# The first attention layer of a two-layer transformer block: values product turned, 1/sum as a power on GpSimd, residual through TensorE

## The chip, the cores and the metric

One Trainium2 chip, all 8 cores, one launch. Each core runs the same program on inputs that are rolled so that its own two batches come first. The metric is the device time of the slowest core, in microseconds (us). Engines are named as in the profile: PE is TensorE (PEld its weight loads), DVE is VectorE, ACT is ScalarE, POOL is GpSimd, SP is SyncE, which issues most loads.

## What is computed

Two layers of cross attention and feed-forward, of which the change touches the first attention alone. Each core computes it for all 16 batches, because the feed-forward layer behind it scales by a maximum over everything.

```python
x = x + _L0_xattn_ref(_layernorm(x), ctx_1024, mask_fk0, Wq, bq, Wk, bk, Wv, bv, Wo, bo)
# _L0_xattn_ref, 16 heads of 16, 64 keys, 512 queries a batch:
score = jnp.einsum('bhqd,bhkd->bhqk', q, k) / jnp.sqrt(jnp.float32(K))
score = score * mask
score = jnp.where(score == 0, jnp.float32(-1000000000.0), score)
align = jax.nn.softmax(score, axis=-1)
ctx = jnp.einsum('bhqk,bhkd->bhqd', align, v)
return ctx.transpose(0, 2, 1, 3).reshape(B, -1, D) @ Wo + bo
x = x + _L0_ffn_ref(_layernorm(x), ...)      # then a second attention and a mixture of experts
```

A score whose product with the mask is exactly 0 is replaced by -1e9, so those keys drop out of the softmax.

## The kernel before

`first_attention` (L174) goes through 64 tiles of 128 queries in 32 steps of two tiles (PAIR), numbered u. It is a software pipeline written out by hand: in the loop over n every engine does the piece of step u = n - lag for each stage, with the lags HT 1 (transposing the normalised rows), QP 2 (query projection), SC 4 (scores, mask, maximum, exponential), PT 5 (transposing the probabilities, product with the values), OT 6 (heads turned back) and OUT 7 (output projection, residual). What an engine does in one n stands in the order of its block, and each engine keeps to that order; semaphores tie the engines together.

In one n, VectorE masks and fills the two tiles (L640, L644), adds the residual of step n - OUT between them (L698), finds the two maxima (L651), divides by the sums of the probabilities (a reciprocal of 16 sums a row, L656, and a product, L660, both for each tile), makes the low f16 part of the heads (L708), of the queries (L715) and of the normalised rows (L721), and takes the statistics of the finished rows (L741). GpSimd adds the fill to the scores (L323, two), subtracts the maximum (L327, two), and adds the output bias to the rows of x (L330). TensorE computes scores (L369), the output projection (L426), transposes of the probabilities (L383) and of the heads (L438), the query projection (L455), transposes of the normalised rows (L467), and the product of probabilities and values (L395): there the transposed probabilities are the weights, 128 columns of f32, and the values of a pair of heads move, 34 columns, of which two are ones and give the sums. ScalarE copies the transposed probabilities out (L523), makes high f16 parts (L553, L563, L534), exponentials (L527), and normalises rows (L578); in steps 4 to 15 of n it also spreads the keys over the heads (L503).

Fill and scores are separate tensors: DVE writes to `fill` a -1e9 where the masked score is 0, and GpSimd adds it. At the start DVE scales the biases (L672), which SP loads behind the first rows of x, ahead of the statistics of the first two batches (L626).

## Time and profile before

| | us |
|---|---|
| median of 3 runs (lowest, highest) | 994.78 (994.66, 997.38) |
| the profiled execution | 999.23 |
| its span, slowest core | 997.5 |
| busy: PE / DVE / ACT / POOL | 773.8 / 826.8 / 557.2 / 437.7 |

The span runs from the first to the last instruction of the slowest core, which is core 7. Busy times count an operation from start to end, so pipelined neighbours overlap a little, and an operation that is held up counts as busy while it waits for its data path. In the views by time, a row gives start, duration, engine, line, operation, tiles and form; xN means that N instructions in a row were merged; the bracket at the end gives the idle time of the engine before it and who ended it. PEclk is the granted TensorE clock as a share of 2.4 GHz.

### The profile page before, as it was taken

The page shows a single profiled execution, that of the slowest core. Times are in us where ns is not written, and L with a number is a line of the kernel's source. Part 1 is how long each engine was busy: PE and PEld are TensorE (multiplying, and loading weights), DVE is VectorE, ACT ScalarE, POOL GpSimd, SP SyncE. Part 2 cuts the span into 40 slices and gives each one's busy share as a digit, 9 for nine tenths or more (in the row PEclk, how much of TensorE's full clock was granted, in tenths as well). Part 3 has the DMA queues.
Part 4 walks back from the last instruction along what each step waited for, and adds up shares of the span by engine and source line. Part 5 has one row for each costly group of instructions (what it writes and reads, how often), then busy time and mean ns, then how long its engine had stood idle before and what let it go on. Part 6 is the DMA issues. An engine that isn't in the chain of part 4 may idle for free. (4 is left out here: it accounts for less than half of the span.)

```text
span 997.5 us, 15960 instructions; the slowest of 8 cores (982.7 to 997.5 us)
## 1 busy us (share of the span) xinstructions
PE 773.8 (78%) x5800; PEld 562.1 (56%) x5800; DVE 826.8 (83%) x1463; ACT 557.2 (56%) x830; POOL 437.7 (44%) x283
## 2 busy tenths in 40 slices
PE   3969898999999999891566666645847696799995
PEld 1658687888888888781232232324416383455663
DVE  5758897899999999956999999992758765878885
ACT  4455563666656666431687888873834462334341
POOL 1347475788888888855899400001005102000000
PEclk8757786899999999976798999986988597999998
DMA  8700000010000000005222100000004100011101
GB/s 232 209 4 7 4 6 7 27 28 7 7 9 7 7 7 7 1 1 155 81 78 76 43 1 1 1 0 22 1 8 123 48 1 1 16 49 49 48 17 43
DMA packets 36790, 35.84 MB, mean 36 GB/s; under 512 B 12258, under 2 KB 33124, under 8 KB 36708
## 3 DMA queue, kind: packets, MB, share of 16 engines
q1 hardware_dynamic: 36516, 34.25, 11.6%
q8 instruction: 49, 0.80, 0.3%
q0 software_dynamic: 192, 0.52, 0.2%
q14 instruction: 33, 0.27, 0.1%
HBM read 24.28 MB, written 10.49 MB: 35 GB/s over the span
## 5 line engine op out<-in xcount | busy, mean ns | idle before, releaser
L323 POOL TENSOR_TENSOR first_probs<-first_probs,wide 128x1024 f32<-128x1024 f32 x64 | 150.8, 2356 | 120.2 <-DVE wide L644 120.2
L1019 PE MATMUL psum<-w_gu,ffn_in_h 128*128 128x512 f16 x384 | 98.4, 396 | 62.0 <-ACT ffn_in_h L1103 44.9
L395 PE MATMUL psum<-first_vbd,first_probs_t 128*128 128x34 f32 x1024 | 133.4, 289 | 4.4 <-DVE wide L660 4.4
L395 PEld LDWEIGHTS psum<-first_vbd,first_probs_t 128*128 128x128 f32 x1024 | 133.1, 210 | 4.9 <-issue 4.9
L327 POOL TENSOR_TENSOR first_probs<-first_probs,first_row_max 128x1024 f32<-128x1024 f32 x64 | 120.4, 1901 | 5.5 <-DVE first_row_max L651 5.5
L1113 ACT ACTIVATE ffn_x<-psum 128x1536 f16<-128x1536 f32 x64 | 94.5, 1477 | 25.0 <-DVE ffn_in_fold L1243 21.4
L527 ACT ACTIVATE first_probs<-first_probs 128x1024 f32<-128x1024 f32 x64 | 67.4, 1058 | 63.3 <-POOL first_probs L327 62.8
L1019 PEld LDWEIGHTS psum<-w_gu,ffn_in_h 128*128 128x128 f16 x384 | 33.9, 101 | 118.3 <-ACT ffn_in_h L1103 52.4
L1728 PE MATMUL psum<-res 128*128 128x512 f16 x408 | 97.0, 389 | 1.5 <-DVE wide L2049 1.5
L640 DVE TENSOR_TENSOR first_probs<-psum,first_mask 128x1024 f32<-128x1024 f32 x64 | 77.8, 1216 | 10.9 <-PE psum L369 10.7
L523 ACT COPY first_probs_t<-psum 128x512 f32<-128x512 f32 x128 | 68.4, 584 | 23.2 <-PE psum L383 23.1
L651 DVE TENSOR_REDUCE first_row_max<-first_probs 128x16 f32<-128x1024 f32 x64 | 77.6, 1212 | 4.0 <-POOL first_probs L323 1.3
L383 PE MATMUL psum<-ident,first_probs 128*128 128x128 f32 x512 | 73.9, 292 | 8.7 <-ACT first_probs_t L523 6.2
L940 POOL TENSOR_SCALAR res<-res,rstd,shift 128x256 f32<-128x256 f32 x64 | 77.9, 1231 | 0.0
L534 ACT ACTIVATE first_q_parts<-psum,query_bias 128x256 f16<-128x256 f32 x64 | 26.8, 471 | 83.8 <-PE psum L455 83.8
L383 PEld LDWEIGHTS psum<-ident,first_probs 128*128 128x128 f32 x512 | 61.8, 150 | 18.1 <-issue 16.8
L369 PE MATMUL psum<-wide,first_q_parts 64*128 64x256 f16 x768 | 58.6, 291 | 17.1 <-DVE first_probs L640 13.3
L1728 PEld LDWEIGHTS psum<-res 128*128 128x128 f16 x408 | 40.6, 100 | 45.4 <-issue 6.4
L1243 DVE TENSOR_TENSOR ffn_in_fold<-ffn_in_fold 128x1536 f16<-128x1536 f16 (+2 forms) x96 | 64.0, 691 | 0.1
L426 PE MATMUL psum<-wo,wide 128*128 128x256 f16 x384 | 53.1, 294 | 10.1 <-issue 8.7
L644 DVE TENSOR_SCALAR wide<-first_probs 128x1024 f32<-128x1024 f32 x64 | 57.5, 899 | 2.2
L1243 DVE TENSOR_TENSOR ffn_in_fold<-ffn_x 128x3072 f16<-128x3072 f16 x32 | 56.8, 1776 | 0.0
(308 smaller groups left out, 1599.3 us busy)
## 6 DMA issues: line engine op xcount, KB each, us to landing
res<-x SPq DMA_DIRECT2D x16, 512.0 KB, 8.7
h_spill<-res SPq DMA_DIRECT2D x32, 256.0 KB, 2.2
res<-expert_cols SPq DMA_DIRECT2D x17, 384.0 KB, 3.3
first_mask<-mask SPq DMA_DIRECT2D x32, 64.0 KB, 3.1
wide<-ctx_T SPq DMA_DIRECT2D x2, 512.0 KB, 3.9
x_spill<-res SPq DMA_DIRECT2D x2, 512.0 KB, 3.9
wide<-x_spill SPq DMA_DIRECT2D x2, 512.0 KB, 6.7
out<-wide SPq DMA_DIRECT2D x8, 128.0 KB, 1.9
```

The lines of the kernel that those rows point to most:

```text
L323: nc.gpsimd.tensor_tensor(v, v, fill[:, t], ALU.add).then_inc(s["filled"], 1)
L327: nc.gpsimd.tensor_tensor(v, v, bc(row_max[:, u % 2, t], 2, KEYS), ALU.subtract).then_inc(s["shifted"], 1)
L383: last = nc.tensor.transpose(ps_p[:, a], pair, g.ident32[:, :])
L395: last = nc.tensor.matmul(ps_v[:, 2 * pair:2 * pair + 2, :].rearrange("p h c -> p (h c)"), probs_t[:, t, a], vbd[:, tile // TPB, pair], st ...
L523: nc.scalar.copy(probs_t[:, t, pairs], ps_p[:, pairs]).then_inc(s["p_t_out"], 1)
L640: nc.vector.tensor_tensor(v, ps_s[:, :, :], bc(mask[:, u % MASKS, t], 1, HEADS), ALU.mult).then_inc(s["masked"], 1)
L651: nc.vector.tensor_reduce(row_max[:, u % 2, t], probs[:, u % 2, t], AX.X, ALU.max).then_inc(s["max"], 1)
L940: last = nc.gpsimd.tensor_scalar(g.res[:, u, :], g.res[:, u, :], g.rstd[:, u:u + 1], g.shift[:, u:u + 1], ALU.mult, ALU.add)
L1019: last = nc.tensor.matmul(g.psum[:, 3 * j + b, :], h16[:, n % 2, k, j, :], w_gu[:, 0, k, S * b:S * (b + 1)], start=(k == 0), stop=(k == KC ...
L1113: nc.scalar.activation(x[:, n % 2, j, GATE:UP + 1, :].rearrange("p m n -> p (m n)"), banks, ACT.Abs, scale=1.0 / WS)
L1243: nc.vector.tensor_tensor(folds[level - 1][:, :, :], of[:, :, 0:half], of[:, :, half:2 * half], ALU.max).then_inc(s[f"fold{level}"], 1)
L1728: last = nc.tensor.matmul(ps[:, 2 * (u % 2) + q, :], w[:, x % WBUF, a, at:at + INTER], h_t[:, b, k, c * S:(c + 1) * S], start=(k == 0 and ...
```

## The change

The product with the values is turned round: `vbd` (32 columns for a pair of heads, without the columns of ones) is now the weight, and the transposed probabilities of both tiles move, 256 columns of f32. A second set of products with `ones_pair` as weights gives each head's sum, on 16 rows each. Both land in PSUM in the layout that the output projection wants, so the transposes of the heads (L438) go. ScalarE copies the sums to `inverse` in SBUF, GpSimd raises them to the power -1 there, and VectorE multiplies once per step (`normalise`). The high part of the heads is made from that product, the low part on GpSimd instead of VectorE. The fill becomes one VectorE operation in place: scores are scaled by -1e-9 times the softmax scale, then (v == 0) - v, so that a dropped score becomes 1, minimum takes the place of maximum, and the exponential scales back; GpSimd's two additions go. The residual enters the output projection as a product of the rows with 64 times the identity, and ScalarE writes the rows back with scale 1/64. The output projection has lag 8 instead of 7. At the start, ScalarE issues the three loads of biases in place of SP, and VectorE takes the first statistics ahead of scaling them.

```diff
-    HT, QP, SC, PT, OT, OUT = 1, 2, 4, 5, 6, 7
+    HT, QP, SC, PT, OT, OUT = 1, 2, 4, 5, 6, 8
     SCALE = 0.25 / (WS * WS)
+    SHARP = -ABSENT
...
-        vbd = st.sb("vbd", [P, B, PAIRS, 2 * VC], F32)
+        vbd = st.sb("vbd", [P, B, PAIRS, 2 * HD], F32)
+        ones_pair = st.sb("ones_pair", [P, 2 * HD], F32)
+        ident_ws = st.sb("ident_ws", [P, P], F32)
...
-                sp.dma_start(key_bias[:, :], io["L0_xattn_bk"].rearrange("(k p) -> p k", p=P), allow_slow_non_contiguous=True).then_inc(loaded["columns"], 16)
...
-                for n in range(SC, N + SC):
-                    u = n - SC
+                for n in range(SC, N + OT):
+                    if live(n, OT):
+                        u = n - OT
+                        pool.wait_ge(s["sums"], u + 1)
+                        nc.gpsimd.tensor_tensor(inverse[:, :, :], inverse[:, :, :], bc(minus_one[:, :], 1, KC).to_broadcast([P, KC, COLS]), ALU.pow).then_inc(s["recip"], 1)
                     for t in range(PAIR):
-                        v = probs[:, u % 2, t]
-                        pool.wait_ge(s["fill"], PAIR * u + t + 1)
-                        nc.gpsimd.tensor_tensor(v, v, fill[:, t], ALU.add).then_inc(s["filled"], 1)
-                    for t in range(PAIR):
-                        v = probs[:, u % 2, t]
-                        pool.wait_ge(s["max"], PAIR * u + t + 1)
-                        nc.gpsimd.tensor_tensor(v, v, bc(row_max[:, u % 2, t], 2, KEYS), ALU.subtract).then_inc(s["shifted"], 1)
-                    pool.wait_ge(s["normed"], u + 1)
-                    rows = g.res[:, PAIR * u:PAIR * (u + 1), :]
-                    nc.gpsimd.tensor_tensor(rows, rows, bc(bias[:, :], 1, PAIR), ALU.add).then_inc(s["biased"], 1)
+                        if live(n, SC):
+                            u = n - SC
+                            v = probs[:, u % 2, t]
+                            pool.wait_ge(s["max"], PAIR * u + t + 1)
+                            nc.gpsimd.tensor_tensor(v, bc(row_max[:, u % 2, t], 2, KEYS), v, ALU.subtract).then_inc(s["shifted"], 1)
+                    if live(n, OT):
+                        u = n - OT
+                        pool.wait_ge(s["o_hi"], u + 1)
+                        nc.gpsimd.tensor_tensor(o_parts[:, u % 2, 1], heads_out[:, u % 2], o_parts[:, u % 2, 0], ALU.subtract).then_inc(s["o_lo"], 1)
+                    if live(n, SC):
+                        u = n - SC
+                        pool.wait_ge(s["normed"], u + 1)
+                        rows = g.res[:, PAIR * u:PAIR * (u + 1), :]
+                        nc.gpsimd.tensor_tensor(rows, rows, bc(bias[:, :], 1, PAIR), ALU.add).then_inc(s["biased"], 1)
...
-                def weigh(u, t):
-                    tile = PAIR * u + t
-                    pe.wait_ge(s["p_t_out"], 2 * tile + 2)
-                    if tile:
-                        pe.wait_ge(s["heads"], tile)
+                def weigh(u):
+                    pe.wait_ge(s["p_t_out"], 2 * PAIR * (u + 1))
+                    if u:
+                        pe.wait_ge(s["heads"], u)
                     else:
                         pe.wait_ge(s["v_stored"], B // VB)
-                    for a in range(PAIRS):
-                        pair = PAIR_AT[a]
-                        last = nc.tensor.matmul(ps_v[:, 2 * pair:2 * pair + 2, :].rearrange("p h c -> p (h c)"),
-                                                probs_t[:, t, a], vbd[:, tile // TPB, pair], start=True, stop=True)
+                    for m in range(KC):
+                        for bank in (ps_d, ps_o):
+                            for j in range(PAIRS // KC):
+                                pair, rows = PAIRS // KC * m + j, slice(2 * HD * j, 2 * HD * (j + 1))
+                                left = ones_pair[:, :] if bank is ps_d else vbd[:, PAIR * u // TPB, pair]
+                                last = nc.tensor.matmul(bank[rows, m, :], left, probs_t[:, :, PAIR_AT.index(pair), :], start=True, stop=True)
                     last.then_inc(s["av"], 1)
...
+                        pe.wait_ge(s["biased"], u + 1)
                         for t in range(PAIR):
+                            nc.tensor.matmul(ps_y[:, t], ident_ws[:, :], g.res[:, PAIR * u + t, :], start=True, stop=False)
                             for k in range(KC):
                                 for i, (a, b) in enumerate(PASSES):
                                     last = nc.tensor.matmul(ps_y[:, t], o_parts[:, u % 2, a, k, P * t:P * (t + 1)], wo[:, b, k],
-                                                            start=(k == 0 and i == 0), stop=(k == KC - 1 and i == 2))
+                                                            start=False, stop=(k == KC - 1 and i == 2))
...
-                    if live(n, OT):
-                        u = n - OT
-                        pe.wait_ge(s["heads"], PAIR * (u + 1))
-                        if u:
-                            pe.wait_ge(s["o_lo"], u)
-                        for t in range(PAIR):
-                            for k in range(KC):
-                                last = nc.tensor.transpose(ps_o[:, k, P * t:P * (t + 1)], heads_out[:, u % 2, t, P * k:P * (k + 1)], g.ident32[:, :])
-                        last.then_inc(s["o_t"], 1)
...
-                        weigh(n - PT, 0)
...
-                        weigh(n - PT, 1)
+                        weigh(n - PT)
...
+                act.dma_start(key_bias[:, :], io["L0_xattn_bk"].rearrange("(k p) -> p k", p=P), allow_slow_non_contiguous=True).then_inc(loaded["columns"], 16)
...
+                        act.wait_ge(s["av"], u + 1)
+                        if u:
+                            act.wait_ge(s["heads"], u)
+                        nc.scalar.copy(inverse[:, :, :], ps_d[:, :, :]).then_inc(s["sums"], 1)
+                    if live(n, OUT):
+                        u = n - OUT
+                        act.wait_ge(s["projected"], u + 1)
+                        nc.scalar.activation(g.res[:, PAIR * u:PAIR * (u + 1), :], ps_y[:, :, :], ACT.Copy, scale=1.0 / WS).then_inc(s["residual"], 1)
...
-                    nc.vector.tensor_tensor(v, ps_s[:, :, :], bc(mask[:, u % MASKS, t], 1, HEADS), ALU.mult).then_inc(s["masked"], 1)
+                    nc.vector.scalar_tensor_tensor(v, ps_s[:, :, :], -SCALE / ABSENT, bc(mask[:, u % MASKS, t], 1, HEADS), ALU.mult,
+                                                   ALU.mult).then_inc(s["masked"], 1)
                     dve.wait_ge(s["masked"], tile + 1)
-                    if u:
-                        dve.wait_ge(s["filled"], tile - 1)
-                    nc.vector.tensor_scalar(fill[:, t], v, 0.0, ABSENT / SCALE, ALU.is_equal, ALU.mult).then_inc(s["fill"], 1)
+                    nc.vector.scalar_tensor_tensor(v, v, 0.0, v, ALU.is_equal, ALU.subtract).then_inc(s["fill"], 1)
 
                 def largest(u, t):
                     tile = PAIR * u + t
-                    dve.wait_ge(s["filled"], tile + 1)
+                    dve.wait_ge(s["fill"], tile + 1)
                     if u >= 2:
                         dve.wait_ge(s["shifted"], tile - 2 * PAIR + 1)
-                    nc.vector.tensor_reduce(row_max[:, u % 2, t], probs[:, u % 2, t], AX.X, ALU.max).then_inc(s["max"], 1)
-
-                def normalise(u, t):
-                    tile = PAIR * u + t
-                    dve.wait_ge(s["av"], tile + 1)
-                    nc.vector.reciprocal(row_sum[:, t], ps_v[:, :, HD]).then_inc(s["recip"], 1)
-                    dve.wait_ge(s["recip"], tile + 1)
+                    nc.vector.tensor_reduce(row_max[:, u % 2, t], probs[:, u % 2, t], AX.X, ALU.min).then_inc(s["max"], 1)
+
+                def normalise(u):
+                    dve.wait_ge(s["recip"], u + 1)
                     if u >= 2:
-                        dve.wait_ge(s["o_t"], u - 1)
-                    nc.vector.tensor_tensor(heads_out[:, u % 2, t].rearrange("p (h d) -> p h d", d=HD), ps_v[:, :, 0:HD],
-                                            bc(row_sum[:, t], 2, HD), ALU.mult).then_inc(s["heads"], 1)
+                        dve.wait_ge(s["o_lo"], u - 1)
+                    nc.vector.tensor_tensor(heads_out[:, u % 2], ps_o[:, :, :], inverse[:, :, :], ALU.mult).then_inc(s["heads"], 1)
...
+                nc.vector.tensor_scalar(ident_ws[:, :], g.ident32[:, :], WS, None, ALU.mult)
...
+                for tile in range(STATS[0].stop):
+                    last = measure(tile)
                 dve.wait_ge(loaded["columns"], 32)
...
-                    if live(n, OUT):
-                        u = n - OUT
-                        dve.wait_ge(s["projected"], u + 1)
-                        dve.wait_ge(s["biased"], u + 1)
-                        rows = g.res[:, PAIR * u:PAIR * (u + 1), :]
-                        nc.vector.scalar_tensor_tensor(rows, ps_y[:, :, :], 1.0 / WS, rows, ALU.mult, ALU.add).then_inc(s["residual"], 1)
                     if live(n, SC):
                         mask_and_fill(n - SC, 1)
+                    if live(n, OT):
+                        normalise(n - OT)
                     if live(n, SC):
                         largest(n - SC, 0)
-                    if live(n, PT):
-                        normalise(n - PT, 0)
-                    if live(n, OT):
-                        u = n - OT
-                        dve.wait_ge(s["o_hi"], u + 1)
-                        nc.vector.tensor_tensor(o_parts[:, u % 2, 1], ps_o[:, :, :], o_parts[:, u % 2, 0], ALU.subtract).then_inc(s["o_lo"], 1)
...
-                    if live(n, PT):
-                        normalise(n - PT, 1)
```

What GpSimd has in its queue for one n in the middle of the loop, before:

```order
L323 TENSOR_TENSOR first_probs<-first_probs,wide 128x1024 x2
L327 TENSOR_TENSOR first_probs<-first_probs,first_row_max 128x1024 x2
L330 TENSOR_TENSOR res<-res,first_bias 128x512
L323 TENSOR_TENSOR first_probs<-first_probs,wide 128x1024 x2
L327 TENSOR_TENSOR first_probs<-first_probs,first_row_max 128x1024 x2
```

and after, with the semaphores that each waits for:

```order
L325 TENSOR_TENSOR wide<-wide,first_minus_one 128x512 [waits first_sums]
L331 TENSOR_TENSOR first_probs<-first_row_max,first_probs 128x1024 [waits first_max] x2
L335 TENSOR_TENSOR wide<-wide 128x512 [waits first_o_hi]
L340 TENSOR_TENSOR res<-res,first_bias 128x512 [waits first_normed]
L325 TENSOR_TENSOR wide<-wide,first_minus_one 128x512 [waits first_sums]
```

The two additions are gone; the power (L325, `inverse` lies in `wide`) stands ahead of the subtractions, and the heads' low part (L335) between them and the bias.

What VectorE has for one n in the middle of the loop, before:

```order
L640 TENSOR_TENSOR first_probs<-psum,first_mask 128x1024
L644 TENSOR_SCALAR wide<-first_probs 128x1024
L698 SCALAR_TENSOR_TENSOR res<-psum,res 128x512
L640 TENSOR_TENSOR first_probs<-psum,first_mask 128x1024
L644 TENSOR_SCALAR wide<-first_probs 128x1024
L651 TENSOR_REDUCE first_row_max<-first_probs 128x16
L656 RECIPROCAL first_row_sum<-psum 128x16
L660 TENSOR_TENSOR wide<-psum,first_row_sum 128x256
L708 TENSOR_TENSOR wide<-psum,wide 128x512
L651 TENSOR_REDUCE first_row_max<-first_probs 128x16
```

and after:

```order
L657 SCALAR_TENSOR_TENSOR first_probs<-psum,first_mask 128x1024
L660 SCALAR_TENSOR_TENSOR first_probs<-first_probs 128x1024
L657 SCALAR_TENSOR_TENSOR first_probs<-psum,first_mask 128x1024
L660 SCALAR_TENSOR_TENSOR first_probs<-first_probs 128x1024
L673 TENSOR_TENSOR wide<-psum,wide 128x512
L667 TENSOR_REDUCE first_row_max<-first_probs 128x16 x2
```

The product with 1/sum (L673) now stands ahead of both maxima, and the residual, the reciprocals and the heads' low part are gone from this queue; what follows (query and row low parts, statistics) is as before, without the second normalisation.

## Rows read from the trace of the kernel before

**Rows 1.** The page: its first line.

```profile
span 997.5 us, 15960 instructions; the slowest of 8 cores (982.7 to 997.5 us)
```

**Rows 2.** Line L698 (residual): durations min/median/max, starts; then VectorE by time.

```profile
L698 DVE SCALAR_TENSOR_TENSOR res<-psum,res x32: 676/683/693, 89.9 to 454.8; 128x512 f32<-128x512 f32 x32
...
204.61 0.68 DVE L698 SCALAR_TENSOR_TENSOR res<-psum,res 128x512 f32<-128x512 f32 x1
...
429.46 0.69 DVE L698 SCALAR_TENSOR_TENSOR res<-psum,res 128x512 f32<-128x512 f32 x1
```

**Rows 3.** Windows of 25 us: PE, PEld, DVE, ACT, POOL busy (count), PEclk, DMA, GB/s.

```profile
100.00:125.00 25.00, 20.90 (x166) 17.65 (x166) 20.34 (x40) 13.88 (x26) 11.91 (x7) 0.73 0.02 4
...
250.00:275.00 25.00, 23.56 (x236) 21.18 (x232) 24.46 (x37) 16.00 (x29) 21.71 (x11) 1.00 0.03 7
```

**Rows 4.** VectorE in order of time, one step.

```profile
214.39 1.21 DVE L640 TENSOR_TENSOR first_probs<-psum,first_mask 128x1024 f32<-128x1024 f32 x1
215.63 0.69 DVE L644 TENSOR_SCALAR wide<-first_probs 128x1024 f32<-128x1024 f32 x1
...
217.08 1.23 DVE L640 TENSOR_TENSOR first_probs<-psum,first_mask 128x1024 f32<-128x1024 f32 x1 [0.15 <-PE psum L369]
218.34 0.98 DVE L644 TENSOR_SCALAR wide<-first_probs 128x1024 f32<-128x1024 f32 x1
219.24 1.21 DVE L651 TENSOR_REDUCE first_row_max<-first_probs 128x16 f32<-128x1024 f32 x1
220.55 0.26 DVE L656 RECIPROCAL first_row_sum<-psum 128x16 f32<-128x16 f32 x1
...
221.18 0.68 DVE L708 TENSOR_TENSOR wide<-psum,wide 128x512 f16<-128x512 f32 x1
...
225.57 1.21 DVE L640 TENSOR_TENSOR first_probs<-psum,first_mask 128x1024 f32<-128x1024 f32 x1
```

**Rows 5.** GpSimd in order of time, the same step.

```profile
216.41 2.36 POOL L323 TENSOR_TENSOR first_probs<-first_probs,wide 128x1024 f32<-128x1024 f32 x1 [1.34 <-DVE wide L644]
...
221.70 3.76 POOL L327 TENSOR_TENSOR first_probs<-first_probs,first_row_max 128x1024 f32<-128x1024 f32 x2
225.42 1.29 POOL L330 TENSOR_TENSOR res<-res,first_bias 128x512 f32<-128x512 f32 x1
227.59 2.36 POOL L323 TENSOR_TENSOR first_probs<-first_probs,wide 128x1024 f32<-128x1024 f32 x1 [0.88 <-DVE wide L644]
```

**Rows 6.** Groups of instructions up to 480 us: busy us, mean ns, idle before.

```profile
L395 PE MATMUL psum<-first_vbd,first_probs_t 128*128 128x34 f32 x1024 | 133.4, 289 | 4.4 <-DVE wide L660 4.4
...
L553 ACT CAST wide<-psum 128x512 f16<-128x512 f32 x32 | 18.8, 589 | 7.1 <-PE psum L438 7.1
...
L780 DVE RECIPROCAL ffn_in_block_inv<-ffn_in_block_step 128x48 f32<-128x48 f32 x2 | 0.9, 453 | 0.1
...
L678 DVE SCALAR_TENSOR_TENSOR bias_rows<-first_value_bias,bias_rows 1x256 f16<-1x256 f32 x1 | 0.4, 411 | 0.0
```

**Rows 7.** All engines in order of time, near the start of the last stage.

```profile
769.80 1.64 POOL L1594 TENSOR_TENSOR res<-res 128x768 f16<-128x768 f32 x1
769.89 1.82 DVE L1909 SCALAR_TENSOR_TENSOR tail_bias_low<-tail_bias_raw,bias_rows 1x256 f16<-1x256 f32 x1
```

**Rows 8.** TensorE in order of time, the step of rows 4.

```profile
214.80 1.04 PE L383 MATMUL psum<-ident,first_probs 128*128 128x128 f32 x8
...
218.64 1.87 PE L395 MATMUL psum<-first_vbd,first_probs_t 128*128 128x34 f32 x16
220.34 1.48 PE L455 MATMUL psum<-first_h_parts,wq 128*128 128x256 f16 x12
```

**Rows 9.** TensorE in order of time, making the values (L356) and queries.

```profile
35.28 1.77 PE L356 MATMUL psum<-wide 128*64 128x128 f16 x48
...
40.16 1.75 PE L455 MATMUL psum<-first_h_parts,wq 128*128 128x256 f16 x12
```

**Rows 10.** VectorE in order of time, at the start.

```profile
12.70 0.17 DVE L672 TENSOR_SCALAR first_key_bias<-first_key_bias 128x2 f32<-128x2 f32 x1 [4.78 <-DMA query_bias<-L_xattn_bq]
```

More of the change, by code:

```diff
@@ L229, in first_attention @@
             "biased",
-            "filled", "max", "shifted", "exp", "p_t", "p_t_out", "av", "recip", "heads", "o_t", "o_hi", "o_lo",
+            "filled", "max", "shifted", "exp", "p_t", "p_t_out", "av", "log", "recip", "heads", "o_hi", "o_lo",
+            "sums", "minus_one",
             "projected", "residual", "stored")}
@@ L309, in _ @@
                 nc.gpsimd.memset(parity[:, :], 0.0).then_inc(s["cleared"], 1)
-                nc.gpsimd.memset(vbd.rearrange("p b a (e c) -> p (b a) e c", e=2)[:, :, :, HD:VC], 0.0).then_inc(s["cleared"], 1)
+                nc.gpsimd.memset(ones_pair[:, :], 0.0).then_inc(s["cleared"], 1)
+                nc.gpsimd.memset(minus_one[:, :], -1.0).then_inc(s["minus_one"], 1)
+                pool.wait_ge(s["minus_one"], 1)
                 pool.wait_ge(s["cleared"], 4)
                 for e in range(2):
-                    rows, one = slice(KEYS * e, KEYS * (e + 1)), e * VC + HD
+                    rows = slice(KEYS * e, KEYS * (e + 1))
@@ L518, in copy_out @@
                     if u:
[L519 removed]
+                        act.wait_ge(s["av"], u)
                     for half in range(2):
@@ L679, in _ @@
                                                ALU.subtract).then_inc(s["value_bias"], 1)
-                for tile in range(STATS[0].stop):
-                    last = measure(tile)
                 finish(0, last)
```

31 lines of the change are left out of this document (16 added, 15 removed).

## The prediction, written before the result was known

> **What bounds the kernel now.** I read the windows of 25 us first. The first attention layer fills the first 455 of 997.5 us [rows 1, 2]; the change touches nothing behind it. From 200 to 430 us the granted clock is 1.00, the 2.4 GHz level, and in 25 us VectorE is busy 24.46, TensorE 23.56 and GpSimd 21.71 us; from 100 to 125 us the clock is 0.73, so part of that stretch ran at the 1.2 GHz level, and no engine is above 21 us [rows 3]. Next the starts of the residual addition (L698), one per step of two tiles: twenty steps from 204.61 to 429.46 us, 11.24 each, and before them nine from 89.93 to 204.61, 12.74 each [rows 2]. Then one step in order of time. On VectorE one operation follows the other from the mask at 214.39 to the next step's at 225.57, with 0.15 us of idle marked [rows 4]. The reader should see that the second fill (L644) takes 0.98 us where the first takes 0.69: it starts at 218.34, while GpSimd's add of 216.41 runs until 218.77, and ends at 219.32, 0.55 us after that [rows 4, 5]. A fill and a GpSimd operation do not run side by side. GpSimd's own step is two adds, two subtractions and the bias: 2 x 2.36, 3.76 and 1.29, or 9.8 us, with waits for the fills around the first add of 1.34 and 0.88 us [rows 5]. With two fills of 0.6 that nobody overlaps, this pair is as full as VectorE.
>
> **VectorE.** I count from start to next start, since neighbours overlap by some 0.08 us (the mask of 217.08 takes 1.23, the fill of 218.34 ends 0.08 after its successor's start). Removed per step: the residual (L698, median 0.68 [rows 2]), 0.6; two normalisations, a reciprocal and a product each, from 220.55 to 221.18, 0.63 each; the heads' low part (L708), 0.6 [rows 4]. Added: one 128x512 product from PSUM, priced as L708, 0.6. The fill gets two SBUF inputs; by width the nearest row is the mask, 1.21 to 1.23, so 1.15 to the next start, where the two fills took 0.61 and 0.90. The mask with a scalar in it costs the same as without: at 128x512 such a form took 0.68 (L698), the plain one 0.68 (L708) [rows 2, 4]. From 11.18: -0.6 - 1.26 - 0.6 + 0.6 + 2.3 - 1.51 - 0.15 of idle = 10.0 us. VectorE alone would save 1.2.
>
> **GpSimd.** The two adds go, 4.7 us. The heads' low part comes, 512 elements from two SBUF inputs, priced as the bias addition, 1.28. The power comes, X. Its price is in no row. From below it is another two-input operation of 512 elements, L330's 1.28 us; nothing suggests that a power is cheaper than an addition. From above I use the operation of this trace that is dearest per element, the reciprocal on VectorE: 0.453 us for 48 elements [rows 6], 9.4 ns each, against 1.2 for the mask's 1024 in 1.21 us [rows 4], so eight times; eight times 1.28 is 10.3. I take twice the addition, 2.57, nearer to the row that ran on the same engine with the same shapes, since it reads and writes as much and computes more.
>
> The Trainium skill bears on this (GPSIMD Engine Reference, "Elementwise — side-by-side cycle accounting"): with three or more operations per element the loop body runs at roughly three operations a cycle. At that page's 1.2 GHz, 512 elements cost an estimated 0.14 us per operation, and 2.57 us would pay for 18 of them; a power of 72 would cost 10.3 and give the time of the dear power below. No run here shows it.
>
> **The order that ties them.** Power(n) stands first in GpSimd's step. VectorE's product waits for it, and queued behind the product are both maxima; the subtractions wait for those, then the low part and the bias, then the next power. And the fill is now barred while GpSimd works: a VectorE operation with two SBUF inputs, 256 elements of one partition, took 1.82 us from 769.89, beside a GpSimd operation from 769.80 to 771.44, while the same form took 0.41 at 13 us [rows 6, 7]. So both fills join the ring: two subtractions 3.72 (221.70 to 225.42), low part 1.28, bias 1.28, two fills 2.3, product 0.6, first maximum 1.13 (1.21 less the overlap): 10.3 + X. That is 11.6 at the addition's price, 12.9 at 2.57, 20.6 at 10.3, against 11.24 before; it breaks even at X = 0.9, which is below the floor. In the old order the second add covered the maximum; in the new one nothing does.
>
> **TensorE.** Removed: two value products, 1.70 each (218.64 to 220.34), and four transposes, 0.5 (eight in 1.04) [rows 8]. Added: two residual products of 256 f32 columns, and 16 products with 32 weights and 256 f32 columns. An f32 product shows as two matmuls (1024 for 512 products [rows 6]). Lower price per 256 columns: f16, 12 in 1.48, or 0.11 without the 0.17 by which ends overlap (218.64 + 1.87 against 220.34); upper: transposes of 128 f32 columns, 0.11 each, so 0.22 [rows 8]. That column groups run side by side is shown by the products that make the values, in which two groups of 64 take turns: 48 of 128 columns in 1.77 us, where 5 us later 12 of 256 without groups took 1.75: twice the columns in the same time [rows 9]. The 32 matmuls thus cost 1.7 (0.11, halved) to 7.0 (0.22, no overlap); I take 3.5, the upper price halved, since the pair of one f32 product shares a group. With 0.9 for the residual, TensorE's step goes from about 10.1 (23.56/25 x 11.24 [rows 3], less some 0.5 of such overlaps) to 10.6 (8.8 to 14.1). At full clock the ring is longer; in the nine slow steps it adds 0.5/0.8, about 0.7 us each.
>
> The Trainium skill (TensorEngine Tiling, "Theoretical Speedup") promises a factor of 4 for operands of at most 32. By it the product costs 1.7 and TensorE 8.8; the trace shows 2 with two groups and nothing for four. It lowers the chance of the third rival, not the sum.
>
> **ScalarE** gains the copy of the sums and the residual, about 0.59 each (L553) [rows 6], on top of 16.0/25 x 11.24 = 7.2 [rows 3]: 8.4, hidden under the ring. **Start:** VectorE waits 4.78 us for the bias columns, until 12.70, and measures only behind them [rows 10]; now the measuring comes first and ScalarE issues those loads: about 2 us saved, 0 to 3. **End:** one more step of lag, a projection and a residual: 3 us.
>
> **Sum**, against the profiled execution's 999.23 us (span 997.5): 20 x (12.87 - 11.24) = +33; nine slow steps x 0.7 = +6; end +3; start -2: +40, or 1039. The median lies 4.4 lower, so 1035. At X = 1.28 it is 20 x 0.35 + 7 = +14, 1009; at 10.3, 20 x 9.4 + 9 x 7.9 + 1 = +260, 1255.
>
> **Rivals.**
> 1. Faster: the fill is not held up, because it fits into GpSimd's pauses, and the power costs an addition. The ring is then 8.0 + 1.28, and VectorE's 10.0 decides, if TensorE's product is at its low price (8.8): 20 x -1.24, and 1.3/0.8 less in each slow step, -15, with +1 for the ends: -39, 956; with TensorE at 10.6 it is 20 x -0.6 + 7 = -5, 990. I put it between, at 973. For it: 4.7 us less on GpSimd. Against it: the fills that end behind GpSimd's operations [rows 4, 5, 7]. It decides if ring plus X stays under 11.2.
> 2. No change: one of the two fills is barred and X is 1.7: ring 10.9, 20 x -0.4 + 7 = -1, or 994. For it: in the old order only the second fill was held up [rows 4]. Against it: behind the subtractions GpSimd has low part, bias and power without a pause, and both fills fall there.
> 3. Slower through TensorE: no overlap of column groups, 14.1 a step plus the present 0.7 of waits: 20 x 3.6 + 9 x 5 = +117, 1112. Against it: the groups of 64 that overlap [rows 9].
> 4. Dear power: X above 5, up to 10.3: 1100 to 1255, 1180 in the middle, since every us of X is paid in 29 steps. For it: nothing in GpSimd's rows does more than one operation per element. Against it: nothing.
> That the change doesn't do what it says isn't among them: the adds are gone from GpSimd's queue whatever happens.
>
> **How the numbers follow.** Forecast (X from 1.28 to 5, ring 11.6 to 15.3, 1009 to 1100): 0.45. Dear power 0.17, TensorE 0.09, faster 0.23, no change 0.06. Slower by over 0.3% (about what a measurement of this kernel can tell from no change): 0.45 + 0.17 + 0.09 = 0.71. The range runs from 968, which leaves out about the lowest third of rival 1 (0.08), to 1200, which leaves out powers above 8.2 us (0.09).
>
> **What would show it.** Right: GpSimd's step in the trace is power, wait, two subtractions, low part, bias, with the wait as long as product and maximum; fills well above 1.23 us that end just behind a GpSimd operation; VectorE idle before the product, released by the power; a step of 12 to 14 us. Wrong: a power near 1.3 us and fills at 1.2, with a step below 11; or TensorE without a gap, the 32-weight products taking over 5 us.

## The result, and the profile after it

The changed kernel takes **3536.34 us** (median of 4 runs, 3525.36 to 3543.22) against 996.08 us for the kernel before in the same series: a ratio of 3.551, 95% interval 3.538 to 3.564. The direction was right, the size was not: 1035 was forecast, and the range ended at 1200. Times here are medians of all runs of a kernel, and ratios leave out the runs in which one die of four cores ran some per cent slower at a lower clock, so the two can differ a little.

The page of the changed kernel: its first line, the busy times, then the span in 40 slices for GpSimd and for TensorE's granted clock.

```profile
span 3541.4 us, 15745 instructions; the slowest of 8 cores (3514.1 to 3541.4 us)
...
PE 799.8 (23%) x5800; PEld 496.5 (14%) x5800; DVE 808.7 (23%) x1304; ACT 592.3 (17%) x894; POOL 2961.4 (84%) x284
...
POOL 3999999999999999999999999999999998800200
...
PEclk8555555555555555555555555555555555997887
```

GpSimd is full from the second slice to the 33rd, and in no other. TensorE, VectorE and ScalarE are mostly idle, and TensorE's clock stands at 5 tenths, the 1.2 GHz level. Where GpSimd's time lies, the costliest groups of the page say (busy us, mean ns, then the idle time before them and what ended it):

```profile
L325 POOL TENSOR_TENSOR wide<-wide,first_minus_one 128x512 f32<-128x512 f32 x32 | 2631.6, 82237 | 25.8 <-ACT wide L558 25.8
...
L673 DVE TENSOR_TENSOR wide<-psum,wide 128x512 f32<-128x512 f32 x32 | 22.1, 691 | 2530.3 <-POOL wide L325 2530.3
...
L660 DVE SCALAR_TENSOR_TENSOR first_probs<-first_probs 128x1024 f32<-128x1024 f32 x64 | 92.3, 1443 | 2.2
...
L657 DVE SCALAR_TENSOR_TENSOR first_probs<-psum,first_mask 128x1024 f32<-128x1024 f32 x64 | 78.2, 1222 | 50.6 <-PE psum L380 50.4
```

The power (L325) takes 82 us, 32 times: 2632 us. VectorE's product behind it (L673) has waited 2530 us for it in all. The mask with its scalar (L657) still costs 1.22 us, as in [rows 4]; the fill (L660) takes 1.44 on average, where it took 0.69 and 0.98.

One step in order of time, VectorE and GpSimd, and two rows of the step behind it (start, duration, what it waited for); it answers to [rows 4, 5]:

```profile
986.14 81.93 POOL L325 TENSOR_TENSOR wide<-wide,first_minus_one 128x512 f32<-128x512 f32 x1 [1.50 <-ACT wide L558]
...
1068.10 0.69 DVE L673 TENSOR_TENSOR wide<-psum,wide 128x512 f32<-128x512 f32 x1 [78.70 <-POOL wide L325]
1068.71 2.33 DVE L667 TENSOR_REDUCE first_row_max<-first_probs 128x16 f32<-128x1024 f32 x2
...
1070.00 3.76 POOL L331 TENSOR_TENSOR first_probs<-first_row_max,first_probs 128x1024 f32<-128x1024 f32 x2 [1.93 <-DVE first_row_max L667]
...
1073.72 1.16 POOL L335 TENSOR_TENSOR wide<-wide 128x512 f16<-128x512 f32 x1
...
1074.40 1.56 DVE L660 SCALAR_TENSOR_TENSOR first_probs<-first_probs 128x1024 f32<-128x1024 f32 x1
1074.84 2.25 POOL L340 TENSOR_TENSOR res<-res,first_bias 128x512 f32<-128x512 f32 x1
...
1077.06 81.92 POOL L325 TENSOR_TENSOR wide<-wide,first_minus_one 128x512 f32<-128x512 f32 x1
...
1078.40 1.23 DVE L660 SCALAR_TENSOR_TENSOR first_probs<-first_probs 128x1024 f32<-128x1024 f32 x1
...
1165.87 2.23 DVE L660 SCALAR_TENSOR_TENSOR first_probs<-first_probs 128x1024 f32<-128x1024 f32 x1
...
1167.29 82.60 POOL L325 TENSOR_TENSOR wide<-wide,first_minus_one 128x512 f32<-128x512 f32 x1 [0.27 <-ACT wide L558]
```

The ring is the one that was foretold, link by link: power, product, first maximum, two subtractions, low part, bias, next power. A turn takes 1077.06 - 986.14 = 90.92 us, of which 8.99 lie outside the power. The first fill is held up behind the low part (1.56 us, until 1075.96) and then holds the bias up (2.25 instead of the 1.29 of [rows 5]). The second fill, beside the power, is not held at all. One turn later it is the other way round: the first fill (2.23 us from 1165.87) lasts into the power's start, and that power takes 82.60 us instead of 81.93. Turns of both kinds follow, 89.9 to 91.9 us long; from 1077.06 to 2803.32 us they take 90.86 on average.

### The profile page after: what moved, and what is told of

Its sections match the earlier page's. It is cut to its first block and busy times, and to the rows that moved or that the text cites. A ratio compares the mean times of both kernels' runs of the same rounds, so it can differ in the third digit from the quotient of the medians.

```text
span 3541.4 us, 15745 instructions; the slowest of 8 cores (3514.1 to 3541.4 us)
## 1 busy us (share of the span) xinstructions
PE 799.8 (23%) x5800; PEld 496.5 (14%) x5800; DVE 808.7 (23%) x1304; ACT 592.3 (17%) x894; POOL 2961.4 (84%) x284
## 5 line engine op out<-in xcount | busy, mean ns | idle before, releaser
L325 POOL TENSOR_TENSOR wide<-wide,first_minus_one 128x512 f32<-128x512 f32 x32 | 2631.6, 82237 | 25.8 <-ACT wide L558 25.8
L408 PE MATMUL psum<-first_probs_t,first_ones_pair 128*32 128x256 f32 x512 | 69.2, 624 | 2446.2 <-DVE wide L673 2446.2
L673 DVE TENSOR_TENSOR wide<-psum,wide 128x512 f32<-128x512 f32 x32 | 22.1, 691 | 2530.3 <-POOL wide L325 2530.3
L572 ACT CAST wide<-wide 128x512 f16<-128x512 f32 x32 | 19.8, 620 | 2551.4 <-DVE wide L673 2551.4
L408 PEld LDWEIGHTS psum<-first_probs_t,first_ones_pair 128*32 128x32 f32 x512 | 21.6, 157 | 2465.7 <-issue 2465.5
L331 POOL TENSOR_TENSOR first_probs<-first_row_max,first_probs 128x1024 f32<-128x1024 f32 x64 | 120.4, 1902 | 105.8 <-DVE first_row_max L667 105.8
L660 DVE SCALAR_TENSOR_TENSOR first_probs<-first_probs 128x1024 f32<-128x1024 f32 x64 | 92.3, 1443 | 2.2
L657 DVE SCALAR_TENSOR_TENSOR first_probs<-psum,first_mask 128x1024 f32<-128x1024 f32 x64 | 78.2, 1222 | 50.6 <-PE psum L380 50.4
L408 PE MATMUL psum<-first_probs_t,first_vbd 128*32 128x256 f32 x512 | 68.5, 613 | 0.0
L437 PE MATMUL psum<-res,first_ident_ws 128*128 128x256 f32 x128 | 46.3, 447 | 79.8 <-POOL wide L335 78.9
```

What stands on the lines that cost most here:

```text
L325: nc.gpsimd.tensor_tensor(inverse[:, :, :], inverse[:, :, :], bc(minus_one[:, :], 1, KC).to_broadcast([P, KC, COLS]), ALU.pow).then_inc(s[ ...
L331: nc.gpsimd.tensor_tensor(v, bc(row_max[:, u % 2, t], 2, KEYS), v, ALU.subtract).then_inc(s["shifted"], 1)
L408: last = nc.tensor.matmul(bank[rows, m, :], left, probs_t[:, :, PAIR_AT.index(pair), :], start=True, stop=True)
L657: nc.vector.scalar_tensor_tensor(v, ps_s[:, :, :], -SCALE / ABSENT, bc(mask[:, u % MASKS, t], 1, HEADS), ALU.mult, ALU.mult).then_inc(s["m ...
L660: nc.vector.scalar_tensor_tensor(v, v, 0.0, v, ALU.is_equal, ALU.subtract).then_inc(s["fill"], 1)
```

## The experiments

Theory A: one term was wrong, the power's price; it is fixed per column, and the rest of the change is about as priced. Rivals: the price depends on the exponent or has a large part per instruction; or the rest of the change costs time as well. Where no other kernel is named, the edits are to the changed kernel, and ratios are against the kernel before. The edits are shown shortened. The kernels with a product, or a power of +1, in the power's place leave out the division by the sums, wholly or for some columns; the others do the whole computation.

### What the power costs

**A product in the power's place.**

```diff
-  nc.gpsimd.tensor_tensor(inverse, inverse, minus_one, ALU.pow)
+  nc.gpsimd.tensor_tensor(inverse, inverse, minus_one, ALU.mult)
```

> The changed kernel with the power replaced by a multiplication of the same operands on the same engine (the output is not divided by the sums, heads come out scaled by minus the sum squared; all else as changed). Theory A (the power alone makes the 3536 us, at 81.9 us each in 32 steps; the ring outside it takes 9.0 us, as 1077.06 less 986.14 less 81.93 gives in the changed kernel's trace): a step of 9.0 to 10.3 plus 1.3, total between 975 and 1015 us. Theory B (other parts of the change, the turned product or the fill behind GpSimd, also cost much): above 1050 us. Theory C (without the power the rest is a gain on VectorE): below 970 us.

982.89 us, ratio 0.988 (0.984 to 0.991). Without the power's price, the change is 1.2% **faster**, and the time lies in theory A's range. Its windows (span of each, then busy us and counts on PE, PEld, DVE, ACT, POOL, granted clock, DMA share, GB/s) answer to [rows 3]:

```profile
250.00:275.00 25.00, 22.02 (x253) 16.07 (x253) 23.55 (x29) 17.87 (x33) 17.29 (x11) 1.00 0.04 9
```

VectorE, GpSimd and the first products with 32 weights, in order of time:

```profile
300.09 1.72 DVE L660 SCALAR_TENSOR_TENSOR first_probs<-first_probs 128x1024 f32<-128x1024 f32 x1
...
302.47 1.23 DVE L657 SCALAR_TENSOR_TENSOR first_probs<-psum,first_mask 128x1024 f32<-128x1024 f32 x1 [0.66 <-PE psum L380]
...
302.90 1.04 POOL L325 TENSOR_TENSOR wide<-wide,first_minus_one 128x512 f32<-128x512 f32 x1
...
304.94 0.68 DVE L673 TENSOR_TENSOR wide<-psum,wide 128x512 f32<-128x512 f32 x1
...
306.01 0.64 PE L408 MATMUL psum<-first_probs_t,first_ones_pair 128*32 128x256 f32 x8
...
306.46 0.61 PE L408 MATMUL psum<-first_probs_t,first_vbd 128*32 128x256 f32 x8
306.90 0.61 PE L408 MATMUL psum<-first_probs_t,first_ones_pair 128*32 128x256 f32 x8
...
313.87 1.04 POOL L325 TENSOR_TENSOR wide<-wide,first_minus_one 128x512 f32<-128x512 f32 x1
```

A step is 313.87 - 302.90 = 10.97 us, and GpSimd's product ends at 303.94, a microsecond before VectorE gets to its own. VectorE closes this step: 23.55 of 25 us busy, plus 0.66 us per step for the scores. Sixteen matmuls with 32 weights take 306.90 - 306.01 = 0.89 us, so the 32 of a step take 1.8.

**The power over half of the columns.**

```diff
-  pow over inverse[:, 0:2]
+  pow over inverse[:, 0]; mult over inverse[:, 1]
```

> The changed kernel with the power over the first 256 of 512 columns and a multiplication over the other 256 (half of the heads are then not divided by their sums). Theory A1 (the power costs per element, 0.16 us a column): 41 us each, total near 2230 us. Theory A2 (a cost per instruction, a library loaded or a slow start): total near 3540 us.

2271.62 us in one run. The line's durations (min/median/max), and the group of the product over the other half:

```profile
L325 POOL TENSOR_TENSOR wide<-wide,first_minus_one x32: 41115/41127/42179, 68.8 to 1644.1; 128x256 f32<-128x256 f32 x32
```

```profile
L326 POOL TENSOR_TENSOR wide<-wide,first_minus_one 128x256 f32<-128x256 f32 x32 | 19.5, 609 | 0.0
```

41.13 us for 256 columns, 81.93 for 512: 0.159 us per column and 0.3 for the instruction. The cost is the operation itself, element by element.

**The exponent +1 instead of -1.**

```diff
-  nc.gpsimd.memset(minus_one, -1.0)
+  nc.gpsimd.memset(minus_one, 1.0)
```

> The changed kernel with +1 as the exponent (the output is not divided by the sums). Theory A1 (the time doesn't depend on the values): 81.9 us each, 3536 us. Theory A3 (a negative exponent takes a slow path, with a division): clearly below, at least 10 us less each, under 3220 us.

3547.81 us in one run, and the group is the same as with -1:

```profile
L325 POOL TENSOR_TENSOR wide<-wide,first_minus_one 128x512 f32<-128x512 f32 x32 | 2630.2, 82194 | 24.9 <-ACT wide L558 24.9
```

The price is the same for -1 and +1, so it isn't that of a negative exponent, and that rival falls; other exponents weren't tried.

### What a power of the price I took would have done

Few enough columns bring X down to the size in the prediction; a third kernel has X between.

```diff
-  pow over inverse[:, 0:2]
+  pow over inverse[:, 0, 0:8]                                # 0:32 in the other
+  mult over inverse[:, 0, 8:256]; mult over inverse[:, 1]    # 32:256 in the other
```

> The changed kernel with the power over 8 of the 512 columns and a product by -1 over the other 504 (all sums but those eight columns keep their size, so 1/sum is left out there). By the lines of 256 and 512 columns the power over 8 takes 0.3 + 8 x 0.16 = 1.6 us, the two products 0.55 each: X = 2.7, near the 2.57 that the prediction took. It tells whether the prediction's sum was right but for X. Theory A (the ring has room: with a product of 1.04 us in the power's place, VectorE's product started 1.01 us after it ended, behind the second fill, so only what X has above 2.05 goes into the step): 10.98 + 0.65 = 11.6 us a step, 983 + 29 x 0.65 = 1002 us. Theory B (the prediction's sum, ring 10.3 + X, each us of X paid): a step of 13.0 us, 1035 to 1045 us.

> The same with 32 columns: power 0.3 + 32 x 0.16 = 5.4 us, products 1.1, X = 6.5. Theory A (ring of the changed kernel, 8.99 us outside the power, once it is long enough to cover the second fill): a step of 15.5 us, 983 + 29 x 4.5 = 1114 us at full clock. Theory B (the prediction's sum): 10.3 + 6.5 = 16.8 us, 1150 us. A third way, C: TensorE's clock falls in the longer pauses and TensorE's work then lengthens the step beyond the ring: over 1130 us with a mean clock well below the 0.91 of the kernel with the product.

1012.08 us, ratio 1.014 (1.010 to 1.018), with 8 columns; 1115.84, ratio 1.120 (1.118 to 1.122), with 32. GpSimd in order of time, 8 columns:

```profile
306.50 1.64 POOL L325 TENSOR_TENSOR wide<-wide,first_minus_one 128x8 f32<-128x8 f32 x1
308.11 0.89 POOL L326 TENSOR_TENSOR wide<-wide,first_minus_one 128x248 f32<-128x248 f32 x1
308.97 0.61 POOL L327 TENSOR_TENSOR wide<-wide,first_minus_one 128x256 f32<-128x256 f32 x1
...
318.56 1.63 POOL L325 TENSOR_TENSOR wide<-wide,first_minus_one 128x8 f32<-128x8 f32 x1
```

and 32 columns:

```profile
301.18 5.42 POOL L325 TENSOR_TENSOR wide<-wide,first_minus_one 128x32 f32<-128x32 f32 x1
...
307.09 0.61 POOL L327 TENSOR_TENSOR wide<-wide,first_minus_one 128x256 f32<-128x256 f32 x1
...
316.68 5.43 POOL L325 TENSOR_TENSOR wide<-wide,first_minus_one 128x32 f32<-128x32 f32 x1
```

With 8 columns X is 309.58 - 306.50 = 3.08 and the step 12.06; with 32 it is 6.52 and 15.50. Outside X the ring takes 8.98 both times, as it takes 8.99 in the changed kernel. So the step is **9.0 + X**, from X = 3 to X = 82. (In some turns a fill lasts into the power's start, as in the changed kernel; the steps then vary, with 32 columns between 14.83 and 16.17 us, and their average stays.) Theory A's total for 32 columns hit (1114 foretold); for 8 columns it was 10 low because X was 3.08 instead of 2.7: the second fill ran into the first product and held it to 0.89 us, where the 32-column kernel's took 0.56. Theory B, the prediction's 10.3 + X, missed both. By this the ring crosses the old step of 11.24 at X = 2.25, an estimate.

### The parts alone, on the kernel before

Three kernels put parts of the change, none with the power, on the kernel before; the fourth has both of them and the low part on GpSimd.

**Residual through TensorE, written back by ScalarE.**

```diff
+  nc.tensor.matmul(ps_y[:, t], ident_ws, g.res[:, tile], start=True, stop=False)    # ahead of the projection
+  nc.scalar.activation(g.res[rows], ps_y, ACT.Copy, scale=1.0 / WS)
-  nc.vector.scalar_tensor_tensor(rows, ps_y, 1.0 / WS, rows, ALU.mult, ALU.add)
```

> The kernel before with one part of the change alone: the residual as a product with 64 times the identity on TensorE, written back by ScalarE, off VectorE. VectorE loses 0.6 us of 11.2 a step and would need 10.5; TensorE gains about 0.9 (two f32 products, from 309.36 to 309.86 and from 310.52 to 310.95 in the multiplication run, each doubled by weight loads) and would need 11.0. Theory A (the priced step of TensorE decides): 11.0, total 988 to 998 us. Theory B (VectorE was the only limit): 10.6, total 975 to 985 us.

1014.36 us, ratio 1.019 (1.017 to 1.021). Both theories missed. Its windows, then VectorE in order of time:

```profile
275.00:300.00 25.00, 24.57 (x228) 21.62 (x229) 21.51 (x36) 15.72 (x28) 21.04 (x12) 1.00 0.03 7
```

```profile
302.72 1.22 DVE L647 TENSOR_TENSOR first_probs<-psum,first_mask 128x1024 f32<-128x1024 f32 x1 [1.49 <-PE psum L370]
```

TensorE is busy 24.57 of 25 us, and VectorE, down from 24.46 [rows 3] to 21.51, waits 1.49 us per step for the scores. The step grows from 11.24 to 11.65. The kernel before was nearly as full on TensorE as on VectorE, and the residual products, 0.9 us per step, are more than TensorE had to spare.

**The fill as one VectorE operation, GpSimd's additions gone.**

```diff
-  nc.vector.tensor_scalar(fill[:, t], v, 0.0, ABSENT / SCALE, ALU.is_equal, ALU.mult)
-  nc.gpsimd.tensor_tensor(v, v, fill[:, t], ALU.add)
+  nc.vector.scalar_tensor_tensor(v, v, 0.0, v, ALU.is_equal, ALU.subtract)
```

> The kernel before with one part of the change alone: the fill as one operation in place on VectorE, GpSimd's two additions gone. Theory A (VectorE is the limit and pays 2 x 1.15 instead of 1.51 a step, with holds behind GpSimd's subtractions): 11.5 to 12, total 1000 to 1012 us. Theory B (GpSimd and the fills as one queue were the limit, 9.8 + 1.2 of 11.2, and that queue now needs 5.1 + 2.3): 10.9 or less, total below 990 us.

1006.39 us, ratio 1.012 (1.010 to 1.014). Windows, then GpSimd in order of time:

```profile
275.00:300.00 25.00, 23.14 (x224) 20.71 (x224) 24.72 (x38) 15.06 (x27) 11.61 (x8) 1.00 0.03 7
```

```profile
297.63 1.90 POOL L324 TENSOR_TENSOR first_probs<-first_row_max,first_probs 128x1024 f32<-128x1024 f32 x1 [6.02 <-DVE first_row_max L647]
...
309.14 1.90 POOL L324 TENSOR_TENSOR first_probs<-first_row_max,first_probs 128x1024 f32<-128x1024 f32 x1 [6.03 <-DVE first_row_max L647]
```

GpSimd loses half of its work and waits 6 us per step; VectorE is full (24.72 of 25) and the step is 11.51, as theory A had it (four of the twenty steps from 185 to 419 us take 12.5). Work went from an engine with slack to the one without.

**Both.**

```diff
   the residual's lines and the fill's lines, as above
```

> The kernel before with both of these parts: residual through TensorE, fill as one operation. VectorE 11.2 - 0.6 - 1.51 + 2.3 - 0.15 = 11.2, TensorE 11.0. Theory A: a step of 11.1 to 11.4, total 990 to 1000 us. Theory B (the old wait of VectorE for GpSimd's additions was worth more than the rows say): below 985 us.

1035.05 us, ratio 1.037 (1.035 to 1.040): a miss. On core 4 the step is 11.97 us at full clock, with TensorE busy 24.29 of 25, which makes 11.6 us a step where 11.0 was expected; on core 5 the step is 13.64. Windows of 0.75 us around the pause ahead of the projection, core 4:

```profile
302.25:303.00 0.75, 0.58 (x12) 0.27 (x6) 0.75 (x3) 0.18 (x1) 0.75 (x1) 1.00 0.00 0
303.00:303.75 0.75, 0.57 (x3) 0.45 (x4) 0.72 (x4) 0.04 (x1) 0.75 (x2) 1.00 0.00 0
303.75:304.50 0.75, 0.75 (x8) 0.69 (x7) 0.75 (x3) 0.75 (x1) 0.75 (x1) 1.00 0.00 0
```

and core 5:

```profile
307.50:308.25 0.75, 0.40 (x7) 0.16 (x2) 0.72 (x3) 0.00 (x0) 0.75 (x1) 1.00 0.00 0
308.25:309.00 0.75, 0.75 (x3) 0.41 (x4) 0.75 (x3) 0.35 (x1) 0.75 (x2) 0.62 0.00 0
309.00:309.75 0.75, 0.75 (x6) 0.54 (x4) 0.75 (x2) 0.75 (x2) 0.75 (x1) 0.50 0.00 0
```

On both cores TensorE pauses 0.35 us; on core 5 the granted clock falls to 0.50 behind it, on core 4 it does not. That is worth 1.67 us a step, and the slowest core sets the time. Why one core loses its clock and the other keeps it isn't settled. It isn't the core as such: two of the twenty steps of core 5 from 172 to 442 us take 11.97, and in other runs of this kernel it was core 6 alone (mean clock 0.887 against 0.908 to 0.914) or core 4 alone (0.891 against 0.906 to 0.914).

**Both, and the heads' low part on GpSimd.**

```diff
+  nc.scalar.copy(heads_t[:, u % 2], ps_o)
-  nc.vector.tensor_tensor(o_lo, ps_o, o_hi, ALU.subtract)
+  nc.gpsimd.tensor_tensor(o_lo, heads_t[:, u % 2], o_hi, ALU.subtract)
```

> As the run before it, and the heads' low part moved to GpSimd: ScalarE copies the turned heads to SBUF once more (0.59 us), the output projection has lag 8. VectorE then needs 10.6, TensorE 11.0, GpSimd with the fills 5.1 + 1.2 + 2.3. Theory A: TensorE sets 11.0, total 985 to 995 us. Theory B (TensorE's waits shrink with VectorE's): 10.6 to 10.8, total 975 to 985 us, which would beat the kernel before.

The output projection has lag 8 here too. 1013.28 us, ratio 1.016 (1.013 to 1.019): a miss again. Windows:

```profile
250.00:275.00 25.00, 25.00 (x239) 21.88 (x239) 23.32 (x36) 17.10 (x30) 14.09 (x10) 1.00 0.03 7
```

TensorE has no pause left, and the step is 11.57. Against this kernel the one with the product in the power's place differs by the turned value product and what goes with it (one normalisation instead of two, ahead of the maxima; the copy of the sums, GpSimd's product, no transposes of the heads) and by the order of the start, and is 2.8% faster by the two ratios, some 28 us. The start is no part of it in the profiled runs: GpSimd's first bias addition begins at 46.61 us here and at 48.90 there. So it is the turned product with its followers that pays: with it TensorE falls from 25.00 to 22.02 us in 25. No run has it alone, and VectorE sheds a normalisation with it; but it was TensorE that was full here. From the first to the eleventh bias addition the gain is 148.55 - 139.92 = 8.6 us, from there to the last 246.47 - 232.72 = 13.8. The windows from 50 to 200 us, first of this kernel and then of the one with the product:

```profile
50.00:200.00 150.00, 128.76 (x1075) 111.84 (x1075) 124.75 (x214) 99.14 (x177) 60.11 (x39) 0.86 0.03 9
```

```profile
50.00:200.00 150.00, 111.26 (x1095) 81.69 (x1096) 130.91 (x205) 103.51 (x183) 76.10 (x52) 0.87 0.03 10
```

### The inverse elsewhere

**VectorE's reciprocal, straight from PSUM.**

```diff
-  nc.scalar.copy(inverse, ps_d); nc.gpsimd.tensor_tensor(inverse, inverse, minus_one, ALU.pow)
+  nc.vector.reciprocal(inverse, ps_d)
```

> The changed kernel with 1/sum as a reciprocal on VectorE straight from PSUM, without ScalarE's copy and GpSimd's power. By the row of the kernel before (0.453 us for 48 elements) 512 columns cost 3.1 to 4.8 us on VectorE. Theory A (VectorE then sets the step: 10.0 + 3.1 to 4.8 = 13.1 to 14.8 us against 11.24): total 1030 to 1070 us. Theory B (other parts cost much): above 1100 us. If VectorE was not the limit but TensorE at 10.6: 1010 us or less.

1095.87 us, ratio 1.100 (1.096 to 1.104), above what was expected. Its group:

```profile
L661 DVE RECIPROCAL wide<-psum 128x512 f32<-128x512 f32 x32 | 107.2, 3350 | 4.4 <-PE psum L404 4.4
```

That is 3.35 us more on the engine that closes the step. The step takes 14.88 and 15.86 us by turns in the trace, 15.4 on average, which is 4.4 more than with the product. TensorE waits 3.90 us per step for VectorE's product, the granted clock behind that wait is 0.50, and from 250 to 275 us it is 0.80 on average.

**ScalarE: logarithm and exponential**, with one table set for both loaded by hand, and with the automatic loads.

```diff
-  nc.scalar.copy(inverse, ps_d); nc.gpsimd.tensor_tensor(inverse, inverse, minus_one, ALU.pow)
+  nc.scalar.activation(inverse, ps_d, ACT.Ln)
+  nc.scalar.activation(inverse, inverse, ACT.Exp, scale=-1.0)
+  nc.scalar.preload_act_table_set("natural_log_exp_and_others")    # ahead of the layer; not in the other
```

> The changed kernel with the inverse taken on ScalarE: Ln of the sums straight out of PSUM, then Exp with scale -1, so GpSimd's power is gone; one table set that holds both functions is loaded by hand ahead of the first layer. The whole computation is done. Theory A (only the power's price made the change slow; the rest is worth 1.2%, as with a product in the power's place): ScalarE has 17.3 to 18.9 us of work in 25, so one more operation of 0.6 us per step of 10.98 fits, and GpSimd loses 1.04 us of a ring that VectorE closes: 975 to 990 us, faster than before. Theory B (ScalarE's copies of the transposed probabilities are already late by 0.84 us for TensorE, and 0.6 to 0.7 us more ahead of them goes into the step): 16 steps of 0.7 us on top of 983, 990 to 1000 us, no change against before.

> The same kernel without the table load by hand: Ln and Exp then come from two table sets, and each step loads two. A table load takes 1.28 us in the changed kernel's profile, so ScalarE's step goes from about 8.7 to 11.3 us. Theory A (ScalarE then sets the step, 11.3 plus its waits, against 10.98): 990 to 1020 us. Theory B (the loads lie in ScalarE's idle time): as with one set, within 0.5% of it.

With one set: **981.06 us, ratio 0.988 (0.986 to 0.990)**, faster than the kernel before, with the whole computation done. With the automatic loads: 1058.23, ratio 1.064 (1.062 to 1.066), above what either theory gave. The kernel with one set has the sets of all other functions loaded by hand too, but that is 8 loads in all, against 64 in the loop and 7 outside it with the automatic loads. ScalarE in order of time with one set:

```profile
309.19 0.57 ACT L65 ACTIVATE wide<-psum 128x512 f32<-128x512 f32 x1
309.80 0.63 ACT L65 ACTIVATE wide<-wide 128x512 f32<-128x512 f32 x1
```

and with the automatic loads:

```profile
305.80 1.28 ACT L554 ACT_TABLE_LOAD   x1
307.09 0.60 ACT L554 ACTIVATE wide<-psum 128x512 f32<-128x512 f32 x1
307.70 1.28 ACT L556 ACT_TABLE_LOAD   x1
309.00 0.63 ACT L556 ACTIVATE wide<-wide 128x512 f32<-128x512 f32 x1
```

The inverse costs 1.2 us on ScalarE instead of 82 on GpSimd. The two loads add 2.57 us per step, and the 77 us between the two kernels are 32 times 2.4: ScalarE has idle time on average, but not there. TensorE's transposes wait up to 4.1 us for the copies that are queued behind, and its clock is 0.86 from 250 to 350 us, where it is 1.00 with one set. With one set the step is 10.93, against 10.97 with the product: the 1.04 us of GpSimd's product were not on the path, as VectorE closes that step.

## Why the prediction was wrong, and where it was right

- **The step that failed: the power's price X.** It was put between an addition (1.28) and eight times that (10.3), from the reciprocal on another engine, and taken at 2.57. It measured 81.93, 32 times the value taken and 8 times the upper end. Nothing in the trace of before excluded more: the prediction itself said "Against it: nothing" of the dear power, and the range still left out powers above 8.2 us. Put into its own ring, 81.9 gives a step of 92; 90.92 came.
- **The ring** was the right mechanism and closes in every kernel with a power, but was put at 10.3 + X where 9.0 + X was measured at X of 3.08, 6.52 and 81.93. The term too many is one of the two fills (1.15): beside the low part the first one was held up, as argued from [rows 4, 7], but the second falls beside the power and isn't. The sentence that a fill and a GpSimd operation do not run side by side was too wide: it held beside the additions, and not beside a power that was already running. By the measured ring the 2.57 taken would give 11.56 a step; between the kernels with 10.97 (983 us) and 12.06 (1012), that is an estimated 999 us, no change. So the forecast of 1035 would have been too high even then, and the ring meets the old step at X = 2.25, not 0.9.
- **VectorE** was right: mask 1.22, product 0.69, fill 1.23 where not held. Of the 10.0 us foretold, the kernel with the product shows 23.55/25 x 10.97 = 10.3; the rest is the first fill's hold (1.72 against 1.23).
- **TensorE's turned product** was priced at 3.5 and took 1.8, near the low end. The Trainium skill's factor of up to 4 (TensorEngine Tiling (Array Packing), "Theoretical Speedup"), which the sum left aside, is what this trace agrees with: 0.89 us for 16 is a quarter of the prediction's upper price of 0.22 each. TensorE's step came to 22.02/25 x 10.97 = 9.7 instead of 10.6. I missed what it was worth: the kernel before was close to full on TensorE too, and this term, with what goes with it, turns three parts that together cost 1.6% into a gain of 1.2%.
- **The early steps** were to lose 0.7 each; without the power's price they gain. From the first to the eleventh of GpSimd's bias additions the kernel before takes 202.59 - 49.13 = 153.5 us, and the one with the product 188.82 - 48.90 = 139.9. Part of this goes with the clock of the core that was profiled: from 50 to 200 us it was 0.73 before and 0.87 with the product. Cores 0 to 5 of the run before, at 0.85 to 0.89, took 147.0 to 149.9 us for these steps.
- **ScalarE** was foretold at 8.4 and shows 17.87/25 x 10.97 = 7.8. On the profiled cores the start (up to the first bias addition, 49.13 and 48.90 us) and the end (from the last bias addition to the table load behind the layer, 456.51 - 439.59 = 16.9 and 437.60 - 421.54 = 16.1) came to 0 and -1 us instead of -2 and +3; beside the rest this is nothing.
- **The rivals.** The dear power (0.17) was the case that came, far outside its own prices. The faster case (973, at an addition's price) is what the kernel with the product shows, 983, though not for its reason: a fill is held up there, and TensorE's relief pays for it. "No change" (0.06) had the ring that was measured, with one fill barred (9.2 + X), but X at 1.7. TensorE without overlap is excluded: the 32 products take 1.8 us, not 7.0.

## What to carry to other kernels

An operation that no row of the trace shows has no upper bound: measure one instruction of it before a ring is built on it, or give the range an open end. Before work is moved between engines, count every engine within a few per cent of full: here each part that relieved VectorE or GpSimd alone cost 1 to 4%, and the kernels that gained all had the turned product, which takes work off TensorE. When a function is to move to ScalarE, see that one table set holds all the functions of the loop and that this set is the one loaded: here the automatic loads switched twice per step between functions that one set holds.

## What was not expected of the hardware

- GpSimd's power costs 0.159 us per f32 column of 128 partitions at both exponents tried (-1 and +1), and 0.3 us per instruction: 1.64, 5.42, 41.13 and 81.93 us for 8, 32, 256 and 512 columns. A product over 512 took 1.04.
- The fill, a VectorE operation with two SBUF inputs, ran in its normal 1.23 us from 1078.40, inside a power that lasted from 1077.06 to 1158.98. The Trainium skill (SBUF — State Buffer, "Who interferes with whom") says that such an operation contends with a GpSimd instruction that reads SBUF. The low part and the bias agree with that (fills of 1.56 and 1.72 us, bias of 2.25 instead of 1.29); the fill inside a running power does not. A power that starts while a fill runs is held, though: 82.60 us instead of 81.93 in the changed kernel, and 6.09 instead of 5.42 with 32 columns. Why the order matters isn't settled.
- Two cores of one run, with the same instructions and the same pause of 0.35 us on TensorE, parted: core 4 kept the 2.4 GHz level, core 5 fell to 1.2 GHz for some 3 us in 18 of its twenty steps from 172 to 442 us, 13.64 us against 11.97.
